# Weighted values right behind the scores, scatters held for them, rank counts in seven matmul records, first weight rows on ScalarE's queue

## The diff under test

On TensorE the weighted values of t-1 move ahead of the queries and keys of t+1, and the rank counts are built by six matmuls (seven records in a trace, the first counting twice) over wider outputs, where there were fifteen: the running count (`fill`) is now included in the last nine columns too, so that VectorE copies it where it added. POOL waits for the weighted values of group n+3 before it sends the scatters of group n. ScalarE copies `pay` of group t-3 at step t, one step later than before. The raw weights of experts 0 and 1 are loaded from ScalarE's queue as those of 2 and 3 were.

```diff
@@ SyncE, ahead of the pipeline
             load_first(1, s_x_early[1])
-            load_raw(0)
-            load_raw(1)
             load_first(2, s_x_early[2])
@@ TensorE, step
-                n = t + 1
-                if live(n):
-                    pe.wait_ge(s_hT_made, n + 1)
...
-                    nc.tensor.matmul(ps[:, 4, :], wq[:]..., hT[:], start=True, stop=True).then_inc(s_q_made, 1)
-                    nc.tensor.matmul(ps[:, 6, :], wk[:]..., hT[:], start=True, stop=True).then_inc(s_k_made, 1)
                 n = t - 1
                 if live(n):
                     apart(pe, (s_p_bd, n * BD + BD),
                               (s_v_copied, n + 1))
...
                     m.then_inc(s_o_made, 1)
                 n = t + 1
                 if live(n):
+                    pe.wait_ge(s_hT_made, n + 1)
...
+                    nc.tensor.matmul(ps[:, 4, :], wq[:]..., hT[:], start=True, stop=True).then_inc(s_q_made, 1)
+                    nc.tensor.matmul(ps[:, 6, :], wk[:]..., hT[:], start=True, stop=True).then_inc(s_k_made, 1)
@@ TensorE, rank counts
-                    nc.tensor.matmul(ps[:, 7, 384:384 + J * E1].rearrange("p (j e) -> p j e", e=E1), ones_row[:],
-                                     fill[0:1].unsqueeze(1).to_broadcast([1, J, E1]), start=True, stop=False)
-                    for j in range(J):
-                        rank = ps[:, 7, 384 + j * E1:384 + (j + 1) * E1]
-                        nc.tensor.matmul(rank, before[:], hot_any[:, j, :], start=False, stop=False)
-                        for i in range(j):
-                            nc.tensor.matmul(rank, ones[:], hot_any[:, i, :], start=False,
-                                             stop=(i == j - 1 and j == J - 1))
-                    for j in range(J):
-                        m = nc.tensor.matmul(ps[:, 7, 384 + J * E1:384 + (J + 1) * E1], ones[:], hot_any[:, j, :],
-                                             start=(j == 0), stop=(j == J - 1))
+                    counts = ps[:, 7, 384:384 + (J + 1) * E1].rearrange("p (j e) -> p j e", e=E1)
+                    nc.tensor.matmul(counts, ones_row[:], fill[0:1].unsqueeze(1).to_broadcast([1, J + 1, E1]),
+                                     start=True, stop=False)
+                    nc.tensor.matmul(counts[:, 0:J], before[:], hot_any[:], start=False, stop=False)
+                    for i in range(J):
+                        m = nc.tensor.matmul(counts[:, i + 1:J + 1], ones[:],
+                                             hot_any[:, i].unsqueeze(1).to_broadcast([P, J - i, E1]),
+                                             start=False, stop=(i == J - 1))
@@ ScalarE, step
-                n = t - 2
+                n = t - 3
                 if live(n):
-                    wait(act, sent[par], pair(n, par, SENT))
+                    wait(act, sent[odd], pair(n, odd, SENT))
...
-                    nc.scalar.activation(pay[:, par, :, :, 0:C], z2[:, par]..., ACT.Copy).then_inc(s_pay_made, 1)
+                    nc.scalar.activation(pay[:, odd, :, :, 0:C], z2[:, odd]..., ACT.Copy).then_inc(s_pay_made, 1)
@@ ScalarE, ahead of the pipeline
-            load_raw(2)
-            load_raw(3)
+            for e in range(4):
+                load_raw(e)
@@ VectorE, step
-                    ev.tensor_tensor(fill[:], fill[:], ps[:, 7, 384 + J * E1:384 + (J + 1) * E1], ALU.add)
+                    ev.tensor_copy(fill[:], ps[:, 7, 384 + J * E1:384 + (J + 1) * E1]).then_inc(s_route, 1)
@@ POOL, step (n = t - 3)
                     apart(pool, (s_route, n * ROUTE + ROUTE),
-                                (s_pay_made, n + 1))
+                                (s_pay_made, n + 1),
+                                (s_o_made, upto(n + 4)))
                     for k in range(K):
                         for j in range(J):
                             g.indirect_dma_start(rows, ...rows_of..., pay[:, odd, k, j, :], ...)
```

More of the change, by code:

```diff
@@ L468, in zero_results @@
                              zeros[:].unsqueeze(1).to_broadcast([P, K * J, C])).then_inc(s_results_zeroed, 16)
[L470 to L474, removed]
             load_first(0, s_x_early[0])
@@ L618, in step @@
                 if live(n):
+                    pe.wait_ge(s_hT_made, n + 1)
+                    if isinstance(n, int) and n == 0:
+                        pe.wait_ge(s_qkv_in, QKV)
+                    nc.tensor.matmul(ps[:, 4, :], wq[:].rearrange("c h s -> c (h s)"), hT[:],
+                                     start=True, stop=True).then_inc(s_q_made, 1)
+                    nc.tensor.matmul(ps[:, 6, :], wk[:].rearrange("c h s -> c (h s)"), hT[:],
+                                     start=True, stop=True).then_inc(s_k_made, 1)
+                n = t + 1
+                if live(n):
                     wait(pe, s_v_copied, n)
@@ L821, in step @@
                                          ACT.Copy).then_inc(s_v_copied, 1)
-                n = t - 2
+                n = t - 3
                 if live(n):
-                    wait(act, sent[par], pair(n, par, SENT))
+                    wait(act, sent[odd], pair(n, odd, SENT))
                     if isinstance(n, int) and n == 0:
                         act.wait_ge(s_pay_zeroed, 1)
-                    nc.scalar.activation(pay[:, par, :, :, 0:C], z2[:, par].unsqueeze(1).to_broadcast([P, K, J, C]),
+                    nc.scalar.activation(pay[:, odd, :, :, 0:C], z2[:, odd].unsqueeze(1).to_broadcast([P, K, J, C]),
                                          ACT.Copy).then_inc(s_pay_made, 1)
@@ L1034, in step @@
                     dve.wait_ge(s_rank_made, n + 1)
-                    ev.tensor_tensor(fill[:], fill[:], ps[:, 7, 384 + J * E1:384 + (J + 1) * E1],
-                                     ALU.add).then_inc(s_route, 1)
+                    ev.tensor_copy(fill[:], ps[:, 7, 384 + J * E1:384 + (J + 1) * E1]).then_inc(s_route, 1)
                     ev.tensor_tensor(rowhot[:], hot[:], ps[:, 7, 384:384 + J * E1].rearrange(
```

## The computation

```python
h = _layer_norm(x, ln1_w, ln1_b)
q, k, v = (jnp.einsum('btc,hcs->bhts', h, W) for W in (Wq, Wk, Wv))
wei = jax.nn.softmax(jnp.where(causal, jnp.einsum('bhts,bhus->bhtu', q, k) * scale, NEG_INF), axis=-1)
attn = jnp.einsum('bhtu,bhus->bhts', wei, v).transpose(0, 2, 1, 3).reshape(B, T, C)
x = x + attn @ Wo + bo
nx = _layer_norm(x, ln2_w, ln2_b)
noisy = nx @ Wr + br + noise * jax.nn.softplus(nx @ Wn + bn)
_, idx = jax.lax.top_k(noisy, 2)
router_out = jax.nn.softmax(jnp.where(topmask, noisy, NEG_INF), axis=-1)
non_skip = jax.nn.sigmoid(nx @ Wsk + bsk)[..., 0] <= 0.5
for e in range(8):
    expert_out += router_out[..., e:e+1] * (jax.nn.relu(nx @ W1[e] + b1[e]) @ W2[e] + b2[e])
final = jnp.where(non_skip[..., None], x + expert_out, x)
```

## Baseline

| | us |
|---|---|
| median of 3 runs | 783.66 |
| lowest, highest | 780.76, 784.92 |
| the profiled execution, its time | 782.85 |
| the profiled execution, its span | 780.3 |

### Profiler output for the unedited kernel

The page is one execution under the profiler, slowest core; times in us unless marked ns, Lnnn a source line. Parts: engine busy times, 40 slices in busy tenths (PEclk is TensorE's granted clock), DMA queues, the critical chain, the costliest instruction groups (busy, mean ns, idle before and its releaser), DMA issues.

```text
span 780.3 us, 19253 instructions
## 1 busy us (share of the span) xinstructions
PE 551.1 (71%) x4844; PEld 418.6 (54%) x4844; DVE 559.3 (72%) x2095; ACT 499.8 (64%) x1081; POOL 433.4 (56%) x490
## 2 busy tenths in 40 slices
PE   2456888888888788889864229999999999720000
PEld 1234657666666566666653217777777777510000
DVE  3445687878887887787874427877877777619998
ACT  4446788778888788887864118888888888600000
POOL 7222376777776777777776722666666666530000
PEclk9677899999999999999996559999999999965555
DMA  8666354554554454554447566767676676219998
GB/s 224 183 205 210 110 137 129 140 144 124 140 149 115 135 150 117 144 142 132 120 112 169 134 234 237 234 227 240 237 244 240 240 236 229 99 55 315 337 337 268
DMA packets 143292, 143.85 MB, mean 184 GB/s; under 512 B 25250, under 2 KB 113411, under 8 KB 143264
## 3 DMA queue, kind: packets, MB, share of 16 engines
q1 hardware_dynamic: 107744, 107.84, 46.3%
q10 hardware_dynamic: 23232, 19.93, 8.1%
q0 software_dynamic: 12288, 15.77, 6.3%
HBM read 73.86 MB, written 62.78 MB: 175 GB/s over the span
## 4 chain that ended last, share of the span: by engine, by line
PE 23%; issue 21%; POOL 19%; DVE 7%; DMA 2%; DVEq 2%; ACT 2%; POOLq 1%; SPq 0%; ACTq 0%
POOL expert_rows L1238 17%; PE ps L573 4%; PE ps L700 3%; PE ps L702 3%; PE ps L701 3%; PE ps L712 3%; PE ps L713 3%; PE ps L714 3%; DVE z L1160 3%; DVE z L1165 2%; ACT hhi L887 1%; DMA hhi<-expert_results 1%; DVEq L1160 1%; POOL pay L1231 1%; DVE hlo L1141 1%
## 5 line engine op out<-in xcount | busy, mean ns | idle before, releaser
L1238 POOL DMA_INDIRECT expert_rows<-pay,rows_of x256 | 253.4, 990 | 113.7 <-issue 89.8
L1255 POOL DMA_INDIRECT expert_results<-z,words x128 | 135.4, 1058 | 106.3 <-DVE z L1127 75.0
L743 ACT ACTIVATE z<-xres,shift,rstd 128x128 f32 (+1 forms) x256 | 105.1, 483 | 35.5 <-DVE shift L989 35.5
L1141 DVE TENSOR_TENSOR hlo<-h,hhi 128x512 fp32r<-128x512 f32 x128 | 89.8, 701 | 45.8 <-ACT hhi L887 43.8
L885 ACT ACTIVATE h<-ps,w1x 128x512 f32<-128x512 f32 x128 | 88.2, 689 | 35.2 <-PE ps L702 31.3
L887 ACT ACTIVATE hhi<-ps,w1x 128x512 fp32r<-128x512 f32 x128 | 87.2, 681 | 0.0
L573 PE MATMUL ps<-ident,z 128*128 128x128 f32 x256 | 44.1, 299 | 35.7 <-ACT z L743 35.5
L712 PE MATMUL ps<-hhi,w2x 128*128 128x512 f32 x128 | 56.7, 443 | 4.2 <-issue 4.2
L955 DVE BATCH_NORM_STATS2 stats<-xres 128x6 f32 (+1 forms) x256 | 52.7, 277 | 8.7 <-DMA xres<-in_r_x 5.0
L700 PE MATMUL ps<-xhi,w1x 128*128 128x512 f32 x128 | 51.8, 404 | 2.1 <-DVE xlo L1116 2.1
L573 PEld LDWEIGHTS ps<-ident,z 128*128 128x128 f32 x256 | 31.6, 156 | 38.5 <-ACT z L743 25.7
(11 more groups left out here) (156 smaller groups left out, 1338.5 us busy)
## 6 DMA issues: line engine op xcount, KB each, us to landing
w1x<-split_weights SPq DMA_DIRECT2D x33, 514.0 KB, 4.1
w2x<-split_weights SPq DMA_DIRECT2D x33, 512.5 KB, 4.9
expert_results<-zeros SPq DMA_DIRECT2D x32, 512.0 KB
pay<-expert_rows SPq DMA_DIRECT2D x33, 264.0 KB, 3.6
xres<-in_r_x SPq DMA_DIRECT2D x32, 256.0 KB, 5.1
hhi<-kT SPq DMA_DIRECT2D x128, 64.0 KB
hlo<-pT SPq DMA_DIRECT2D x128, 64.0 KB
hhi<-expert_results SPq DMA_DIRECT2D x16, 512.0 KB, 6.0
```

The costliest lines, as they stand in the source:

```text
L743: m = nc.scalar.activation(z[:, j:j + 1], tile(xres, n, j), ACT.Identity, bias=shift[:, which, j:j + 1], scale=rstd[:, which, j:j + 1])
L1141: ev.tensor_tensor(hlo[:, c], h32[:, c % 2], hhi[:, c].bitcast(F32), ALU.subtract).then_inc(s_h_lo, 1)
L1238: g.indirect_dma_start(rows, bass.IndirectOffsetOnAxis(ap=rows_of[:, odd, k * J + j:k * J + j + 1], axis=0), pay[:, odd, k, j, :], None, b ...
L1255: g.indirect_dma_start(results, bass.IndirectOffsetOnAxis(ap=words[:, slot, j:j + 1], axis=0), yrow[slot][:, j, :], None, bounds_check=K * ...
```

## A guess before measuring

The prediction took POOL to bound the stage in which the change acts, and summed 783.7 + 6 (hold) + 2 (added wait per group) - 2 (loads) to about 789.5 us, with a range of 782.5 to 796.5 us.

## Timing with the edit

Slower: a run takes 2.4% more time than it did.

| | before | after |
|---|---|---|
| median, us | 783.28 | 801.32 |
| lowest, highest, us | 780.76, 784.92 | 799.58, 806.10 |
| span of the profiled execution, us | 780.3 | 798.5 |

The ratio is 1.0237, with a 95% interval of 1.0216 to 1.0259. The forecast was slower, 789.5 us within 782.5 to 796.5, so the direction held, and the size lies above the range.

A forecast was written before the change was run, and what follows sets the result against it.

The forecast's parts named there:

- POOL bounds the stage, and a delay of its first scatter stays to the end: In the scatter stage, the other engines run at POOL's pace; a first scatter some 6 us later stays to the end.
- The forecast's 11.45 us for each group: POOL's time per group, from 366.5 us between first and last scatter over 32 groups; the change takes nothing from it.
- The hold costs some 6 us once: At POOL's first scatter: waiting for the newest group's weighted values, ending near 209.5 us, starts it some 6 us later, once.
- the later copy of the payload, which the forecast said POOL does not wait for: On ScalarE: the later copy frees it from waiting for old scatters, but POOL does not wait for that; no term.
- One wait more in each group, 0.1 us, 2 to 3 us in all: On POOL: an added wait with its register costs perhaps 0.1 us per group, 2 to 3 us in all, by estimate.
- TensorE's new order costs nothing (the sum has no term for it), and its shorter step is not what POOL waits for: On TensorE: no cost given for the order; nine rank matmuls fewer shorten the step, but POOL does not wait for it.
- The loads on ScalarE's queue bring the start forward by 1 to 3 us: At the start: weight rows reach ScalarE's queue in their order of use, which may bring the start forward 1 to 3 us.

## Afterwards

### Why the direction was right and the size was not

The main cause of the measured 18 us: POOL's scatters bound the first stage from their first one on, and the change let the first one start 15.0 us later (103.1 instead of 88.1 us) and added 0.07 us to each group, with nothing taken from POOL's work. About 3 of the 15 us come from the loads that moved to ScalarE's queue, 6 from the values ahead of the queries on TensorE, and 6 from POOL's wait for the values (the hold). With these three put back together the kernel took 783.8 us, and the one before 783.3.

- *POOL bounds the stage, and a delay of its first scatter stays to the end.* Right. From the last scatter to the end it is 325.6 us after and 325.7 before, and each part put back moved first and last scatter the same way, by 3.5 and 4.5 us (hold), 7.0 and 7.4 us (order), 3.3 and 2.0 us (loads). The hold loosens this a little: with the loads put back POOL waited seven times for the weighted values later on, and 1.3 of the 3.3 us were lost again before the last scatter. The forecast's 11.45 us for each group divides by 32 a stretch that ends with the last group's eighth scatter; from first scatter to first scatter it is 11.53 us, and nothing hangs on it.
- *The hold costs some 6 us once.* Right in size as the change stands: the first scatter followed the row numbers by 7.1 us instead of 1.2. But the later copy of the payload, which the forecast said POOL does not wait for, hides behind the hold: with the hold alone put back the scatter waits for that copy and starts 4.0 us behind the row numbers, and the kernel took 795.7 instead of 801.3 us, 5.6 us less where hold and added wait together were put at 8.
- *One wait more in each group, 0.1 us, 2 to 3 us in all.* Right: groups that nothing delayed went from 11.30 to 11.36 us apart (means of those of the first 26 steps under 11.45 us, 17 before and 16 after), about 2 us in all. First to last scatter grew by 3.3 us; the rest lies in single groups, and without the hold it still took 368.8 us against 366.5 before.
- *TensorE's new order costs nothing (the sum has no term for it), and its shorter step is not what POOL waits for.* The first half failed, and it is the largest error, 7.2 us; the shorter step indeed gave nothing. The order was read from the steady state at 200 us, where TensorE is not the limit. But POOL's first scatter came after 20.53 us of idle time that ended with the row numbers, so until then the chain through TensorE and ScalarE sets POOL's start. In those steps the spread of the probabilities (SyncE's transfers into block-diagonal form) lands late, and the weighted values waited 3.0, 6.5 and 5.9 us for it with the queries behind them; the next probabilities then came later too, because ScalarE makes them after its copy of those queries. With the old order alone put back the row numbers of the first group came at 88.6 instead of 96.0 us, and the kernel took 794.2 us.
- *The loads on ScalarE's queue bring the start forward by 1 to 3 us.* This step had the wrong sign. The first normed rows came 3.0 us later (14.1 instead of 11.1 us), since 1 MB more of loads now runs beside the small weights that the first step needs; the value weights took 9.5 us to land instead of 5.9. With the loads alone put back the first scatter came 3.3 us earlier and the kernel took 798.3 us. On this the Trainium skill, page "DMA: Bandwidth & Descriptors", section "Issuing engines are not separate DMA queues", says that transfers run on the same 16 DMA engines and interleave, whichever engine started them; the trace agrees, by the same 5.9 and 9.5 us.

Put together: the forecast sum was +6 for the hold, +2 for the groups and -2 for the loads; measured by taking each back it is 5.6 for the hold with its share of the groups, 7.2 for the order, which the forecast put at nothing, and 3.1 for the loads, 15.9 us, and 17.5 us for all three at once.

Why the spread of the probabilities takes 9 us in the first steps, before the change as after it, was read from the traces alone: transfers run at 300 GB/s until just before TensorE goes on, with the stores of the cut weights among them. No kernel without those stores was run.

### What to carry to other kernels

A saturated engine is delayed by whatever delays its first piece of work, so a change around it has to be followed through the first steps of the pipeline, where other waits are last, and not only through the steady state. In an engine that works in order, a reorder is judged by what the piece that moves ahead may have to wait for: all that is now behind it inherits that wait. Loads that are issued behind small, urgent ones should be moved to another queue with care: here 1 MB moved from behind the value weights to ScalarE's queue made these land 9.5 us after their issue instead of 5.9.

### What the runs showed that was not expected

- A wait on one more semaphore, with a register for its value, cost POOL 0.07 us per group even where the weighted values had ended 3 us before (the gap ahead of a group's first scatter is 0.74 us with it and 0.67 without). In the last five groups, which are written out and need no register, the gap went only from 0.54 to 0.57 us.
- Nine rank matmuls fewer per group, 288 in all, are not seen in the time: with all but this and the later payload copy taken back TensorE was busy for 544.4 instead of 551.1 us, 6.7 us less, and the kernel took 783.8 us, against 783.3 before. The other 6.4 of the 13 us by which TensorE's busy time fell go with the rest of the change, and where they went was not traced.
